# A four-layer graph network on one core: attributes gathered once, edge harmonics applied to gathered rows

**Trace summary.** How to read it: one execution, slowest core, us unless ns; L and a number is a source line. 1 busy time by engine, 2 the same in 40 slices (tenths; PEclk the granted TensorE clock), 3 DMA queues, 4 the chain that set the end, 5 groups by cost and what they waited for, 6 DMA issues and landing times. The chain is left out here.

```text
span 8180.7 us, 134442 instructions
## 1 busy us (share of the span) xinstructions
PE 7488.0 (92%) x36856; PEld 4048.2 (49%) x36856; DVE 6088.4 (74%) x12165; ACT 2821.6 (34%) x6378; POOL 4144.8 (51%) x3581
## 2 busy tenths in 40 slices
PE   8899999978888788987888878999999999999998
PEld 7844444434555478884555577333333333333332
DVE  6677777757777689994444466788888888888886
ACT  6622222213333367772222266222222222222221
POOL 0034344337777633346777700455555565565564
PEclk9999999999898888888999989999999999999999
DMA  8922222212232244442222267778778778778786
GB/s 306 337 44 38 38 37 39 38 33 46 48 48 48 40 152 161 159 154 58 47 47 47 42 232 261 273 280 283 270 274 284 271 274 282 272 276 280 272 277 211
DMA packets 639738, 1345.56 MB, mean 164 GB/s; under 512 B 123100, under 2 KB 239772, under 8 KB 639272
## 3 DMA queue, kind: packets, MB, share of 16 engines
q1 hardware_dynamic: 437736, 1068.26, 37.1%
q0 software_dynamic: 180320, 177.17, 12.6%
q10 hardware_dynamic: 21600, 99.17, 3.3%
HBM read 1038.53 MB, written 305.67 MB: 164 GB/s over the span
## 5 line engine op out<-in xcount | busy, mean ns | idle before, releaser
L1443 POOL TENSOR_TENSOR e_rs<-e_rs,e_a 128x1024 f32<-128x1024 f32 x392 | 925.6, 2361 | 1114.4 <-DVE e_rv L1659 1096.5
L568 POOL DMA_INDIRECT table_X<-e_so,e_si x392 | 642.7, 1640 | 820.6 <-ACT e_so L545 550.3
L1646 DVE TENSOR_TENSOR e_ft<-e_tb,e_a 128x1536 f32<-128x1536 f32 x392 | 688.1, 1755 | 497.2 <-PE e_tb L1726 494.1
L1743 PE MATMUL e_acc<-e_rs,e_w 128*64 128x512 f32 x3136 | 926.7, 603 | 4.2 <-POOL e_rs L1443 4.2
L831 PE MATMUL e_acc<-e_f,e_w 96*96 96x512 f32 (+3 forms) x2548 | 796.9, 606 | 0.0
L1062 DVE TENSOR_TENSOR e_pq<-e_ww,e_gb 96x512 f32<-96x512 f32 x588 | 376.4, 679 | 550.7 <-PE e_gb L1141 549.0
L1743 PE MATMUL e_acc<-e_rv,e_w 128*64 128x512 f32 x2352 | 780.9, 597 | 0.0
L1752 PE MATMUL e_acc<-e_ft,e_w 128*32 128x512 f32 x4704 | 751.5, 598 | 0.0
L1659 DVE TENSOR_TENSOR e_rv<-e_rv,e_a 128x1536 f32<-128x1536 f32 x392 | 686.2, 1751 | 0.7 <-DMA e_rv<-e_spill_v 0.7
L1646 DVE TENSOR_TENSOR e_ft<-e_tb,e_xv 128x1536 f32<-128x1536 f32 x392 | 685.0, 1747 | 0.0
L1133 PE MATMUL e_eb<-e_xt,e_w 80*96 80x512 f32 (+1 forms) x1176 | 589.1, 625 | 12.7 <-DVE e_sv L1067 12.6
(11 more groups left out here) (192 smaller groups left out, 15527.5 us busy)
## 6 DMA issues: line engine op xcount, KB each, us to landing
e_rs<-e_spill_s SPq DMA_DIRECT2D x784, 512.0 KB, 5.9
e_rv<-e_spill_v SPq DMA_DIRECT2D x1568, 192.0 KB, 6.0
table_H<-n_h ACTq DMA_DIRECT2D x98, 640.0 KB
e_xv<-e_spill_v SPq DMA_DIRECT2D x196, 192.0 KB
table_AGG<-n_zero ACTq DMA_DIRECT2D x49, 648.0 KB
n_a<-table_AGG SPq DMA_DIRECT2D x98, 324.0 KB, 4.1
n_x<-in_X SPq DMA_DIRECT2D x49, 640.0 KB, 7.7
table_X<-n_y SPq DMA_DIRECT2D x49, 640.0 KB, 5.1
```

The costliest lines, as they stand in the source:

```text
L568: pool.indirect_dma_start(self.core.d[self.table], bass.IndirectOffsetOnAxis(ap=self.index[at.b][:, t:t + 1], axis=0), self.out[at.b][:, t ...
L1443: pool.tensor_tensor(o, o, A0[at.b][:, :].unsqueeze(1).broadcast_to([P, 2, GR]), ALU.mult).then_inc(ss_made.sem, 1)
L1646: dve.tensor_tensor(FT[c % 2][:, 3 * h:3 * h + 3, :], TB[2 * (c % 2) + h][:, :].unsqueeze(1).broadcast_to([P, 3, GR]), x[at.b][:, :, :], A ...
L1743: ins = pe.matmul(AS[S * half:S * (half + 1), :], lhs, rhs, start=j < 2, stop=True, skip_group_check=True)
```

**Timings so far.**

| what | before |
|---|---|
| median of 3 runs | 8191.09 us (8187.72 to 8192.27) |
| profiled execution: time, span | 8182.39 us, 8180.7 us |
| TensorE busy / VectorE / ScalarE / GpSimd | 92% / 74% / 34% / 51% |
| granted TensorE clock, mean | 0.946 |
| first groups of `edges1` and `edges2` begin at about | 1828 us and 3700 us |
| last add of `edges0`, `edges1`, `edges2` issued at about | 1811, 2848 and 4724 us |
| DMA share of the core's 16 engines, `n0` | 0.88 |

**Reference program.**

```python
# layer 1 (layer 2 is alike, with a silu MLP on 12 inputs and 100 hidden, and no alpha)
h = silu(edge_scalars @ (Wfc1 / 4));  w0, w1, w2, w3 = split(h @ (Wfc2 / 8), [64, 64, 32, 32])
f0 = x0 @ Wl1_0 * a * inv8                                # x0: the 64 scalars of the normed node row
f1 = einsum('num,uv->nvm', x1, Wl1_1) * a[..., None] * inv32   # x1: the 32 vectors
e0 = f0[edge_src];  e1 = f1[edge_src]
sh0 = edge_attr_sh[:, :1];  sh1 = edge_attr_sh[:, 1:4]    # the harmonics of an edge, four numbers
mid0 = w0 * e0 * sh0
mid1 = w3 * einsum('eum,em->eu', e1, sh1) / sqrt(3.0)
mid2 = w1[:, :, None] * e0[:, :, None] * sh1[:, None, :]
mid3 = w2[:, :, None] * e1 * sh0[:, :, None]
# scalars out: [mid0, mid1] @ Wl2_s; vectors out: [mid2, mid3] @ Wl2_v; then summed over the edges of each dst
```

**Patch.**

1. z of every edge is gathered once and kept in SBUF (`core.z`): that of `src` by 196 indirect DMAs on GpSimd during `n0`, that of `dst` tile by tile in `edges0`. The convolutions issue no gathers of z.
2. The convolutions scale the four harmonics of an edge by its z (`weigh`) and put them on the gathered rows, with edges on partitions, in VectorE operations over all four tiles (`scale`, `dot`). The harmonic's outer product with the 32 vectors is taken after the second linear layer (`outer`). The selection matmuls, and the three-fold first layer, are gone: two matmuls of the first layer and two of the second a tile stay.
3. Gather indices are copied from DRAM by SyncE's queue, scatter indices by VectorE; both were copied by GpSimd. This holds in all edge passes. Rows are gathered three groups ahead in the convolutions.
4. In `edges1` ScalarE applies the norm and the relu to the rows, in one operation a tile; VectorE did it in two.

```diff
+def gather_attributes(core, pool, end, here):
+    for t in range(core.edge_groups * T):
+        pool.indirect_dma_start(core.z[end][:, t:t + 1], None, core.d["Z"],
+                                bass.IndirectOffsetOnAxis(ap=core.cols[end][:, t:t + 1], axis=0)
+                                ).then_inc(here, 16)
+    pool.wait_ge(here, 16 * core.edge_groups * T)
...
@@ edges_conv, GpSimd @@
                 def body(at):
-                    rows_more, z_more = at.within(-2, n), at.within(-z_ahead, n)
...
-                        ga.index_of(pool, at.back(-2))
...
-                        gz.index_of(pool, at.back(-z_ahead))
-                    if at.within(1, n):
-                        sc.index_of(pool, at.back(1))
+                    more = at.within(-3, n)
+                    if more:
+                        rows_free(at.next())
                     for t in range(T):
-                        if rows_more:
-                            ga.fetch(pool, at.back(-2), t)
-                        if z_more:
-                            gz.fetch(pool, at.back(-z_ahead), t)
+                        if more:
+                            ga.fetch(pool, at.back(-3), t)
                         if at.within(1, n):
                             sc.add(pool, at.back(1), t)
...
@@ edges_conv, VectorE @@
+                def scale(at):
...
+                    dve.tensor_copy(B[at.b][:, :, D:D + S], row[at.b][:, :, 0:S]).then_inc(scaled.sem, 1)
+                    dve.tensor_tensor(B[at.b][:, :, 0:S], row[at.b][:, :, 0:S],
+                                      EY[at.b][:, :, 0:1].broadcast_to([P, T, S]), ALU.mult).then_inc(scaled.sem, 1)
+                    for t in range(T):
+                        ins = dve.tensor_scalar(B[at.b][:, t, S:D].rearrange("p (i u) -> p i u", i=3),
+                                                row[at.b][:, t, S:D].rearrange("p (u i) -> p i u", i=3),
+                                                EY[at.b][:, t, 0:1], None, ALU.mult)
+                def dot(at):
...
+                    dve.tensor_tensor(VR[:, :, :].rearrange("p t (u i) -> p t u i", i=3),
+                                      row[at.b][:, :, S:D].rearrange("p t (u i) -> p t u i", i=3),
+                                      EY[at.b][:, :, 1:4].unsqueeze(2).broadcast_to([P, T, V, 3]), ALU.mult
+                                      ).then_inc(vr_made.sem, 1)
...
+                    dve.tensor_reduce(B[at.b][:, :, D + S:2 * P], VR[:, :, :].rearrange("p t (u i) -> p t u i", i=3),
+                                      AX.X, ALU.add).then_inc(dotted.sem, 1)
+                def products(at):
...
+                    for h in range(2):
+                        dve.wait_ge(filled.sem, filled.at(at, h + 1))
+                        dve.tensor_tensor(GG[at.b][:, h, :], LB[h][:, :], WW[at.b][:, h, :], ALU.mult
+                                          ).then_inc(made.sem, 1)
+                def outer(at):
+                    for h in range(2):
+                        dve.wait_ge(part_out.sem, part_out.at(at, h + 1))
...
+                        dve.tensor_tensor(TMP[:, 2 * h:2 * h + 2, :].rearrange("p t (u i) -> p t u i", i=3),
+                                          a.unsqueeze(3).broadcast_to([P, 2, V, 3]),
+                                          EY[at.b][:, 2 * h:2 * h + 2, 1:4].unsqueeze(2).broadcast_to([P, 2, V, 3]),
+                                          ALU.mult).then_inc(outer_made.sem, 1)
+                    for h in range(2):
+                        dve.wait_ge(outer_made.sem, outer_made.at(at, h + 1))
+                        u = sc.U[at.b][:, 2 * h:2 * h + 2, S:D]
+                        dve.tensor_tensor(u, u, TMP[:, 2 * h:2 * h + 2, :], ALU.add).then_inc(sc.u_ready.sem, 1)
...
+                def body(at):
+                    ahead = at.within(-2, n)
+                    products(at)
+                    if norm and ahead:
+                        statistics(at.back(-2))
+                    outer(at)
+                    if norm and ahead:
+                        factors(at.back(-2))
+                    if ahead:
+                        weigh(at.back(-2))
+                    sc.dve(dve, at)
                     if norm:
                         sc.place(dve, at)
-                walk(dve, n, body)
+                    sc.index_of(dve, at)
+                    if ahead:
+                        scale(at.back(-2))
+                        dot(at.back(-2))
+                walk(dve, n, body, ahead=2)
...
@@ edges_conv, TensorE @@
+                def body(at):
+                    more = not at.last(n)
+                    fill(at)
+                    if at.has(1):
+                        sc.pe(pe, at.back(1))
+                    if more:
                         gates(at.next(), 0)
-                    if not at.first():
-                        mix(at.back(1))
-                    fill(at, 1)
...
+                        turn(at.next())
+                    mix(at)
+                    if more:
                         gates(at.next(), 1)
...
                         gates(at.next(), 2)
@@ edges0, GpSimd @@
+                def fetch(at, t):
+                    ga.fetch(pool, at, t)
...
+                    pool.indirect_dma_start(ZG[at.b][:, t:t + 1], None, d["Z"],
+                                            bass.IndirectOffsetOnAxis(ap=ga.index[at.b][:, t:t + 1], axis=0)
+                                            ).then_inc(z_here.of(at), 16)
```

More of the change, by code:

```diff
@@ L528, in place, with index_of @@
         dve.tensor_copy(core.target[self.end][:, bass.ds(at.g * T, T)], self.own[:, :]).then_inc(placed.sem, 1)
+    def index_of(self, dve, at):
+        if at.has(2):
+            dve.wait_ge(self.added.of(at.back(2)), self.added.at(at.back(2)))
+        if self.placing:
+            dve.wait_ge(self.placed.sem, self.placed.at(at))
+        apart(self.core, dve, at)
+        dve.tensor_copy(self.index[at.b][:, :], self.core.target[self.end][:, bass.ds(at.g * T, T)]
+                        ).then_inc(self.indexed.sem, 1)
     def pe(self, pe, at):
@@ L546, in act @@
                            self.bank[h][:, 0:2 * self.width], ACT.Copy).then_inc(self.out_ready.sem, 1)
[L548 to L558, removed]
     def add(self, pool, at, t):
@@ L630, in edges0 @@
         ga = Gather(core, ctx, name, "H", "dst")
+        ZG = [sbuf(nc, ctx, f"e0_zg{b}", [P, T]) for b in range(2)]
+        z_here = core.moves("e0_z_here", T)
+        z_kept = core.count("e0_z_kept", 1)
         sc = Scatter(core, ctx, name, "X1", "src", D, front, placing=True)
@@ L681, in _, with index_of @@
             def _(sp):
+                def index_of(at):
+                    if at.has(2):
+                        sp.wait_ge(z_here.of(at.back(2)), z_here.at(at.back(2)))
+                    ga.index_of(sp, at)
+                for g in (0, 1):
+                    index_of(At.of(g))
                 def body(at):
@@ L688, in body @@
                     sc.sp(sp, at)
-                walk(sp, n, body)
+                    if at.within(-2, n):
+                        index_of(at.back(-2))
+                walk(sp, n, body, ahead=2)
             @block.scalar
@@ L854, in edges_conv @@
     nc, d, n = core.nc, core.d, core.edge_groups
-    width = AW if norm else D
-    n_out = D + 1 if norm else D
-    k96, l2 = 1 / np.sqrt(96), PACKS[name]["l2"][1]
+    width, n_out = (AW, D + 1) if norm else (D, D)
+    NF = n_out + V
+    r32 = 1 / np.sqrt(32.0)
     c_l2 = 1.0 if norm else float(np.cos(np.pi / 8) / (np.sqrt(8.0) * np.sqrt(96.0)))
+    k_in = d[hidden_in].shape[0]
     with ExitStack() as ctx:
[L860 to L873, removed]
@@ new lines, in edges_conv @@
+        W, w, _, _ = load_pack(core, ctx, name, [
+            ("fc2", 0, P, 0, 2 * P, 1 / 8 if norm else 1 / 10),
+            ("l1", 0, S, 0, P, 1 / 8), ("l1", S, P, 0, P, r32),
+            ("l1", 0, V, P, 2 * P, r32), ("l1", V, S, P, 2 * P, 1 / 8), ("l1", S, 96, P, 2 * P, 1 / 8),
+            ("l1", 96, P, P, 2 * P, r32),
+            ("l2", 0, 96, 0, 2 * NF, c_l2), ("l2", 96, P, 0, NF, c_l2),
+            ("l2", 96, P, NF, 2 * NF, c_l2 / np.sqrt(3.0))], {})
+        two = lambda tag, shape: [sbuf(nc, ctx, f"{name}_{tag}{b}", shape) for b in range(2)]
@@ L885, in edges_conv @@
+        ed_in = core.moves(f"{name}_ed_in")
+        at_in = core.moves(f"{name}_at_in")
+        weighed = core.count(f"{name}_weighed", 1)
+        scaled = core.count(f"{name}_scaled", 3)
+        vr_made = core.count(f"{name}_vr_made", 1)
+        dotted = core.count(f"{name}_dotted", 1)
         turned = core.count(f"{name}_turned", 2)
@@ L888, in edges_conv @@
         gate_out = core.count(f"{name}_gate_out", 3)
-        filled = core.count(f"{name}_filled", 9)
-        made = core.count(f"{name}_made", 14)
+        filled = core.count(f"{name}_filled", 2)
+        made = core.count(f"{name}_made", 2)
         mixed = core.count(f"{name}_mixed", 2)
```

(160 more changed lines are left out.)

314 lines of the change are left out of this document (111 added, 203 removed).

**Effect.** Slower: a run takes 1.6% more time than it did.

The changed kernel takes 8331.58 us (median of 4 runs, 8313.14 to 8338.59) against 8191.68 us before: the ratio is 1.0165, with a 95% interval of 1.0144 to 1.0185. It is 140 us slower. The profiled execution has a span of 8324.8 us against 8180.7 us.

The account below looks back on a forecast made before the run. The prediction took GpSimd's chain of adds to bound the convolutions after the change, and TensorE to bound `edges0`, with `edges3` likewise unchanged. 8191 - 137 - 152 - 10 + 15 = 7907, stated as 7915 us, range 7800 to 8010.

Parts of the forecast that it names:

- The step that failed: In `edges3`: it stays unchanged, like `edges0`, which is bound by TensorE, 99.5% busy with GpSimd at 37%; no time counted.
- the chain of adds into the table: In `edges1` and `edges2`: adds awaiting landings hold a group at 17.2 us, saving 137 us and 152 us.
- shorter prologues: A term of the sum beside the two convolution gains: about 10 us saved.
- the 10 us estimated: In the convolutions: TensorE goes from some 17.5 us a group to about 10, estimated from the matmuls left.
- The charge for `n0`: In `n0`: 196 z gathers fit on idle GpSimd, but DMA engines are 88% busy, so 15 us is added.
- The strongest way to slower: VectorE and TensorE alternate: `edges1` +74 us, `edges2` -113; small packets cost `n0` 140 us; 8282 us. Slower overall: 0.03.
- The sum: Whole kernel: 8191 - 137 - 152 - 10 + 15 = 7907 us, stated as 7915 us.

**Why the prediction was wrong.**

The forecast was 7915 us, some 276 us faster, with slower given 3 chances in 100; measured were 8331.6 us, 140 us slower. One step failed, and it carried the sign.

**The step that failed** was the sentence that `edges3`, like `edges0`, stays as it is because TensorE bounds it. The change took the gather indices from GpSimd, which copied them out of SBUF just before use, and had SyncE's queue load them from DRAM. The forecast counted that as work taken off GpSimd and asked only whether GpSimd bounds the pass; it put the load and its place in SyncE's order at nothing. But TensorE takes its input in `edges3` from a product that GpSimd makes, and GpSimd came to that product only behind the gather that waited for the index. In `edges3` SyncE's queue carries the replicated rows, whose issues wait for TensorE to free a buffer; the index load stood behind 12 such issues (8.3 us), then took 5.6 us to land. In the group looked at, GpSimd waited 14.9 us for it, with a gather that was two groups early, and the product that TensorE needed stood behind that gather. TensorE waited 5.9 us there, 260 us in the pass (4 us before), and ran its next matmuls at a granted clock of 0.57; its matmuls were busy 145 us longer in the pass. The pass went from 3086 to 3487 us.

**The main cause is shown, not argued.** With the index copied by GpSimd again in `edges3` alone, and all else as in the changed kernel, the kernel took 7924.7 us. With the loads kept and only issued some 40 us before their use, it took 7927.1 us. With nothing but that load put into the kernel before, it took 8572.1 us, 386 us more than the 8185.9 us measured beside it. Of the 401 us that `edges3` lost, the two repairs gave back 399 and 400 us, and the load alone took 390 us in the kernel before. The changed kernel without the late load is 3.2% faster than the kernel before.

**In the convolutions the mechanism was right and the gain somewhat smaller.** The forecast said that the chain of adds into the table, each waiting for the landing of the one before, sets the time of a group once the z gathers and the index copies are gone, at 4 x 4.29 = 17.2 us, and that this gives 137 and 152 us and some 10 us of shorter prologues. It took a group of `edges1` for 20.0 us before; its own rows, 15 of 74 instructions in 100 us in both passes, give 20.3 us, so the first of the two gains should have read 152 us as well. Measured were 144.7 us (with the node pass behind it) and 117.5 us, 262 us against the 299 forecast. Mean time from add to add fell in `edges1` from 5.04 to 4.32 us (983.3 and 842.2 us for 195 steps; the last add before is issued at 2858.6 us, not at about 2848 us), in `edges2` from 5.02 to 4.46 us (978.0 and 869.6 us). The second is 0.17 us a step above 4.29; 15 of the 48 first adds of a group in that pass come more than 5 us after the add before them, and in the stretch looked at it was the landing of that add that was late. What makes it late was not tried.

**What gave the gain is shown only in part.** Putting four z gathers a group back cost 58 us in all, not the 498 us of their issue time: they had filled a wait. Most of the rest lies where GpSimd had copied three indices between two groups, about 1.8 us a group more than without, some 177 us of the two passes by the timelines. TensorE's work fell to 12.3 and 11.9 us a group (70.9 and 66.9 us in 100), at granted clocks of 0.80 and 0.77, and not to the 10 us estimated; it did not set the group, and no run shows what the rewritten arithmetic gave by itself.

**The charge for `n0` is open.** The forecast had added 15 us for 196 z gathers beside DMA engines that are 88% busy. In the pair of traces compared the pass ended 0.3 us earlier than before. But its length differs between executions: 417.3 and 409.2 us in the two traces without these gathers, 417.0, 423.0, 425.2 and 431.0 us in the four with them. The means differ by 11 us, so the traces neither confirm nor refute the charge. `edges0` took 4 to 5 us more in each of the four (1415.2 to 1416.4 us against 1411.2 and 1411.4 us), where the forecast had none; the cause was not tried.

**Slower came by another way than the one named.** The strongest way to slower that the forecast gave was VectorE and TensorE alternating in the convolutions, with small packets slowing `n0` by 140 us. The convolutions got faster, and `n0` did nothing of that size. The sum, which has `edges3` unchanged, is 7915 us and lies 0.1% from the 7924.7 us of the kernel in which only the late load is undone. That closeness is partly luck: in that kernel's trace the convolutions gave 272 us where 299 had been forecast, and most of the difference is made up by the 8 us by which the sum was rounded up and by the 10 us by which the trace of the kernel before is shorter than the 8191 us that the sum started from.

**What to carry to other kernels.**

When a small load moves to another engine's queue, read that queue's order first: what the load stands behind, what those issues wait for, and when it is used. A prefetch that is early itself but waits for a late index holds back the urgent instruction behind it on its engine (here a product whose input was ready at 5929.0 us ran at 5940.4 us), and taking work off an engine can make it slower. If the data sits in SBUF already, a copy of under 2 us is cheap against a load of 2 KB that lands 5.6 us after its issue; if it is loaded, issue it well ahead: 40 us before its use, in a group of some 63 us, it cost nothing. The same move can pay in one pass and cost in another: off GpSimd, the index copies seem to have given most of the gain in the convolutions, where GpSimd's chain sets the time, and their late replacement cost `edges3` 401 us. So judge it pass by pass.

When issues are taken out of an engine's stream, look whether they stood in a wait. Here taking out four z gathers of 1.27 us each a group was worth 58 us in two passes instead of 498 us, because a landing had to be awaited in that time anyway.

**What the runs showed of the hardware.**

An index load of 2 KB in 128 packets, issued by SyncE behind its copies of the replicated rows, took 5.60 us from issue to landing; the DMA share was 0.99 until 5935 us and 0.57 in the 5 us after. The page of the Trainium skill "DMA: Bandwidth & Descriptors", section "Issuing engines are not separate DMA queues", says that transfers run on the same 16 engines whichever engine starts them; here the load and the large transfers beside it were all issued by SyncE, so no run here shows that.

GpSimd's adds with nothing between them, at the end of `edges1`, follow one another by 3.6 to 3.7 us within a group: 1.55 us of issue and 2.1 to 2.2 us until the landing was seen. With one row gather between them it is 4.3 us, so a gather between two adds costs about 0.6 us, not its 1.3 us. The same page, section "Anatomy of one DMA — SWDGE (gpsimd) path", puts the fixed cost of a DMA that GpSimd issues at about 2.0 us, most of it the receipt of the last write. The 2.1 us of waiting here agree with that, but the 1.55 us for which GpSimd is busy with the issue come on top: an add costs the chain 3.65 us.

After a wait of 5.93 us TensorE came back with a granted clock of 0.57 of full speed in the window of 5 us in which it resumed, 0.75 in the next and 1.00 after that; eight matmuls that take 1.94 us at full clock took 3.68 us. So a stall cost `edges3` 8.2 us a group (401.4 / 49) where the wait of TensorE itself was 5.3 us (260.4 / 49); the rest are matmuls that were busy 145 us longer in the pass, 3.0 us a group.
